# Two attention stages as one straight program each, with the row maxima sent by ScalarE's queue half a step ahead

**Trace summary.** How to read it: one execution, slowest core, us unless ns; L and a number is a source line. 1 busy time by engine, 2 the same in 40 slices (tenths; PEclk the granted TensorE clock), 3 DMA queues, 4 the chain that set the end, 5 groups by cost and what they waited for, 6 DMA issues and landing times. The chain is left out here.

```text
span 3168.0 us, 62539 instructions
## 1 busy us (share of the span) xinstructions
PE 2685.0 (85%) x22340; PEld 1376.8 (43%) x22404; DVE 2116.9 (67%) x6687; ACT 1702.1 (54%) x2375; POOL 478.0 (15%) x1074
## 2 busy tenths in 40 slices
PE   5865667664899958999899999999899989998678
PEld 4753455543799812333233323333333323332168
DVE  4435567653566457888688877888688868884056
ACT  4651334333466601666566666666566656666523
POOL 3541111111555410000000000000000000000043
PEclk9986888887899955999899999999899989999889
DMA  5567778774775452022112202220220221020184
GB/s 196 192 201 160 167 150 183 153 164 109 227 232 173 165 139 49 5 56 56 38 21 56 52 9 53 56 52 5 57 52 18 43 56 42 16 56 9 43 246 154
DMA packets 284615, 309.81 MB, mean 98 GB/s; under 512 B 124717, under 2 KB 236625, under 8 KB 284249
## 3 DMA queue, kind: packets, MB, share of 16 engines
q1 hardware_dynamic: 284280, 305.48, 38.0%
HBM read 199.45 MB, written 105.66 MB: 96 GB/s over the span
## 5 line engine op out<-in xcount | busy, mean ns | idle before, releaser
L985 ACT ACTIVATE causal_probs<-causal_s_bank 128x1024 f32<-128x1024 f32 (+3 forms) x1280 | 1090.6, 894 | 538.0 <-PE causal_s_bank L911 342.5
L1032 DVE TENSOR_REDUCE causal_part<-causal_m_bank 128x1 f32<-128x512 f32 x1536 | 1012.7, 686 | 182.2 <-PE causal_m_bank L954 171.9
L954 PE MATMUL causal_m_bank<-causal_KA,causal_QA 96*128 96x512 bf16 (+3 forms) x2560 | 820.2, 366 | 49.6 <-PEq L116 31.4
L911 PE MATMUL causal_s_bank<-causal_QA,causal_KA 99*128 99x512 bf16 (+3 forms) x2560 | 718.6, 352 | 59.3 <-issue 41.3
L938 PE MATMUL causal_o_bank<-causal_probs,causal_V 128*17 128x512 f32 (+3 forms) x5120 | 595.6, 537 | 0.4 <-ACT causal_probs L985 0.4
L1029 DVE CUSTOM_DVE_ANT_0 causal_junk<-causal_m_bank,causal_mask_q 128x128 bf16<-128x128 f32 (+3 forms) x1024 | 484.3, 483 | 148.1 <-PE causal_m_bank L954 148.1
L954 PEld LDWEIGHTS causal_m_bank<-causal_KA,causal_QA 96*128 96x128 bf16 x2560 | 213.1, 98 | 742.1 <-DVE causal_part L1032 343.4
L1021 DVE CUSTOM_DVE_ANT_0 window_junk<-window_m_bank,window_mask_q 128x192 bf16<-128x192 f32 x1024 | 295.0, 354 | 179.4 <-PE window_m_bank L951 174.9
L911 PEld LDWEIGHTS causal_s_bank<-causal_QA,causal_KA 99*128 99x128 bf16 x2560 | 244.3, 99 | 275.6 <-issue 60.2
L1054 POOL TENSOR_SCALAR causal_neg<-causal_top 128x16 f32<-128x16 f32 x64 | 16.2, 253 | 1676.3 <-DVE causal_top L1039 1676.3
L985 ACT ACTIVATE window_probs<-window_s_bank 128x1024 f32<-128x1024 f32 x128 | 130.7, 1023 | 234.3 <-PE window_s_bank L906 234.3
(11 more groups left out here) (152 smaller groups left out, 2856.7 us busy)
## 6 DMA issues: line engine op xcount, KB each, us to landing
window_QA<-q_parts SPq DMA_DIRECT2D x102, 256.0 KB, 4.8
window_KA<-k_parts SPq DMA_DIRECT2D x102, 256.0 KB, 6.4
causal_QA<-q_parts SPq DMA_DIRECT2D x102, 256.0 KB, 4.8
causal_KA<-k_parts SPq DMA_DIRECT2D x102, 256.0 KB, 6.6
window_V<-values SPq DMA_DIRECT2D x32, 544.0 KB, 7.3
q_parts<-first_parts SPq DMA_DIRECT2D x32, 384.0 KB, 2.8
k_parts<-first_parts SPq DMA_DIRECT2D x32, 384.0 KB, 3.8
q_parts<-middle_parts SPq DMA_DIRECT2D x32, 384.0 KB, 2.9
```

What stands on the lines that cost most here:

```text
L911: last = pe.matmul(bank[:, off:GW], KA[0:ROWS + PARTS, buf, j, PAD + kb * P:PAD + (kb + 1) * P], QA[0:ROWS + PARTS, buf, j, PAD + g * GW + ...
L954: last = pe.matmul(bank[:, 0:n], q_tile(t), KA[0:ROWS, buf, j, PAD + c * GW:PAD + c * GW + n], start=True, stop=True)
L985: act.activation(probs[:, n_pv % 2, 2 * half:2 * half + 2, off:GW], s_bank[:, n_half % 2, :, off:GW], ACT.Exp, scale=score_scale).then_inc ...
L1032: ins = dve.tensor_reduce(part[:, j, t, c:c + 1], bank[:, 0:n], AX, ALU.max)
```

**Starting point.**

- time, median of 3: 3160.97 us (3159.26 to 3164.11)
- profiled execution: 3169.8 us, its span 3168.0 us
- busy: TensorE, VectorE, ScalarE, GpSimd: 2685.0, 2116.9, 1702.1, 478.0 us
- causal exponentials (ScalarE): 1090.6 us in 1280 instructions
- causal maxima (VectorE): 1012.7 + 484.3 us
- banded maxima (VectorE): 295.0 us in 64 units
- mean DMA rate: 98 GB/s

**Reference program.**

```python
# banded
scores = jnp.einsum('bhnqd,bhnkd->bhnqk', qb, kw) * scale
scores = jnp.where(valid[None, None], scores, -jnp.inf)     # |key - query| <= 32
attn = jax.nn.softmax(scores, axis=-1)
out = jnp.einsum('bhnqk,bhnkd->bhnqd', attn, vw)
...
# causal
scores = jnp.einsum('bhqd,bhkd->bhqk', q, k) * DIM_K ** (-0.5)
scores = jnp.where(causal_mask[None, None], m_inf, scores)
attn = jax.nn.softmax(scores, axis=-1)
out = jnp.einsum('bhqk,bhkd->bhqd', attn, v)
```

**Change tried.** Loop and blocks are gone: all 16 steps of a stage are one block of straight code, with constant addresses and counting semaphores, and no barrier inside. Maxima run LEAD units ahead of the exponentials (20 of 40 units in the causal stage, 3 of 4 in the banded one) where they ran a whole step ahead. ScalarE issues the store of `low` right after its copy, and in the next slot, behind that slot's exponentials and the copy of the outputs, waits for the store and issues the fetch into QA. The operands of step 0 are loaded after the setup's barrier where they were loaded before it. What else the diff holds follows from the unrolling.

```diff
+    LEAD = 3 if windows else 20
+
     turn_at = [unit_of[group_jobs[g] - 1] + (1 if windows else 2) for g in range(QG)]
...
             @block.sync
             def _(sp):
-
-                load(sp, 0, 0, qk_in[0])
                 if windows:
...
-                sp.wait_ge(qk_in[0], 16 * ROW_LOADS)
...
+        def slots():
+
+            return [(n, (n - LEAD) // U, (n - LEAD) % U) for n in range(STEPS * U + LEAD + 2)]
+
+        def exp_at(k):
+            return 0 <= k < STEPS
+
+        def turned_in(n):
+
+            return [(k, g) for k in range(STEPS) for g in range(QG) if k * U + turn_at[g] == n]
+
+        def copied_in(n):
+
+            return [(k, g) for k in range(STEPS) for g in range(QG) if k * U + LEAD + last_unit[g] + 1 == n]
...
+        order = []
+        for n, k, u in slots():
+            todo = [(n // U, "job", i) for i in jobs_at[n % U]] if n < STEPS * U else []
+            after = min(2, (len(todo) + 1) // 2) if k >= 0 else 0
+            before = len(todo) - after
+            if exp_at(k):
+                order.append((k, "scores", (u, 0)))
+            order += todo[:(before + 1) // 2]
+            if exp_at(k):
+                order.append((k, "scores", (u, 1)))
+            order += todo[(before + 1) // 2:before]
+            if 0 <= n - LEAD - 1 < STEPS * U:
+                order.append(((n - LEAD - 1) // U, "values", (n - LEAD - 1) % U))
+            order += todo[before:]
+            order += [(x, "turn_top", g) for x, g in turned_in(n)]
...
             @block.sync
             def _(sp):
-                n_low = 0
-
-                def fetch(n):
-
-                    k, g = n // QG, n % QG
-                    sp.wait_ge(low_kept[n % LOWS], 16 * (n // LOWS + 1))
-                    sp.dma_start(QA[ROWS:ROWS + PARTS, max_buf[k], :, PAD + g * GW:PAD + (g + 1) * GW],
-                                 scr["low"][n]).then_inc(low_in[k][g], 16)
-
+                load(sp, 0, 0, qk_in[0])
+                sp.wait_ge(qk_in[0], 16 * ROW_LOADS)
+                load(sp, 1, 1, qk_in[1])
+                load_v(sp, 0, 0, v_in[0])
                 for n, k, u in slots():
...
-                    for _ in turned_in(n):
-
-                        sp.wait_ge(low_done, n_low + 1)
-                        sp.dma_start(scr["low"][n_low].rearrange("r j (t q) -> (r j t) q", t=TG),
-                                     low[:, n_low % LOWS, :]).then_inc(low_kept[n_low % LOWS], 16)
-                        if n_low:
-                            fetch(n_low - 1)
-                        n_low += 1
...
+                    if u == 0 and 0 < k < STEPS:
+
+                        sp.wait_ge(s_done, 2 * k * U)
+                        if k >= 2:
+                            sp.wait_ge(pv_done, (k - 1) * U)
+                    if u < 2 and 0 <= k < STEPS - 2:
+                        load(sp, k + 2, (k + 2) % BUFS, qk_in[(k + 2) % BUFS], operands=(u,))
+                    if u == 2 and 0 <= k < STEPS - 1:
+                        load_v(sp, k + 1, (k + 1) % BUFS, v_in[(k + 1) % BUFS])
...
             @block.tensor
...
-                    if half == 0 and k and u == last_unit.get(g - 1, -1) + 1:
-
-                        pe.wait_ge(low_in[k - 1][g], 16)
+                    if half == 0 and u == last_unit.get(g - 1, -1) + 1:
+
+                        pe.wait_ge(low_in[buf][g], 16 * arrivals(k))
...
             @block.scalar
             def _(act):
                 n_half = n_pv = 0
+
+                def fetch(n):
+
+                    k, g = n // QG, n % QG
+                    act.wait_ge(low_kept[n % LOWS], 16 * (n // LOWS + 1))
+                    act.dma_start(QA[ROWS:ROWS + PARTS, k % BUFS, :, PAD + g * GW:PAD + (g + 1) * GW],
+                                  scr["low"][n % (BUFS * QG)]).then_inc(low_in[k % BUFS][g], 16)
+
...
                         act.activation(o_sb[:, n // 2 % 2, n % 2 * GW:(n % 2 + 1) * GW], o_bank[:],
                                        ACT.Copy).then_inc(o_copied, 1)
+                    for k, g in turned_in(slot - 1):
+                        fetch(k * QG + g)
                     for k, g in turned_in(slot):
...
                         act.activation(low[:, n % LOWS, :], bank_of(k, "turn_top", g)[0:PARTS * HG * TG, 0:P],
                                        ACT.Copy).then_inc(low_done, 1)
+                        act.wait_ge(low_done, n + 1)
+                        act.dma_start(scr["low"][n % (BUFS * QG)].rearrange("r j (t q) -> (r j t) q", t=TG),
+                                      low[:, n % LOWS, :]).then_inc(low_kept[n % LOWS], 16)
...
-        with nc.Block() as block:
-            part_of_program([0], [((1, 1), (0, 0))], block, exp=False)
-        m.barrier_and_clear()
-
-        with nc.Fori(0, LOOPS) as i:
-            with nc.Block() as block:
-                part_of_program([BUFS * i + k for k in range(BUFS)],
-                                [(((BUFS * i + k + 2) % STEPS, (k + 2) % BUFS), (BUFS * i + k + 1, (k + 1) % BUFS))
-                                 for k in range(BUFS)], block)
-            m.barrier_and_clear()
-
-        with nc.Block() as block:
-            part_of_program([STEPS - 1], [None], block, maximum=False)
         m.barrier_and_clear()
```

More of the change, by code:

```diff
@@ L41 @@
 BUFS = 3
-LOOPS = (STEPS - 1) // BUFS
 Q_BLOCKS = [0, 1, 0, 1, 2, 0]
@@ L711, in attention_phase @@
         low_kept = [m.sem(f"low_kept{i}") for i in range(LOWS)]
-        low_in = [[m.sem(f"low_in{k}{g}") for g in range(QG)] for k in range(BUFS)]
+        low_in = [[m.sem(f"low_in{k}_{g}") for g in range(QG)] for k in range(BUFS)]
         out_done = [m.sem(f"out_done{i}") for i in range(2)]
@@ L724, in load @@
                 for i, part in enumerate(blocks):
-                    src = scr["qk"][which].rearrange("o h d p s -> (o h) d p s")[bass.ds(step * HG, HG), :, part, :]
+                    src = scr["qk"][which].rearrange("o h d p s -> (o h) d p s")[step * HG:(step + 1) * HG, :, part, :]
                     sp.dma_start(dst[i:ROWS:len(blocks), buf, :, PAD:PAD + S],
@@ L729, in load_v @@
         def load_v(sp, step, buf, arrived):
-            src = scr["v"].rearrange("s (t c) -> t s c", t=STEPS)[bass.ds(step, 1)]
+            src = scr["v"].rearrange("s (t c) -> s t c", t=STEPS)[:, step]
             for i, first in enumerate((0, WQ) if windows else (PAD,)):
@@ L735, in load_v @@
                 sp.dma_start(dst.rearrange("p u j c -> p u (j c)"),
-                             src[:, first:first + S].rearrange("o (u p) c -> p (o u) c", p=P)).then_inc(arrived, 16)
+                             src[first:first + S].rearrange("(u p) c -> p u c", p=P)).then_inc(arrived, 16)
         with nc.Block() as block:
@@ L775, in attention_phase @@
         m.barrier_and_clear()
[L777 to L825, removed]
@@ new lines, in slots, with arrivals @@
+        def slots():
[6 more added lines that the diff above has]
+            return [(k, g) for k in range(STEPS) for g in range(QG) if k * U + LEAD + last_unit[g] + 1 == n]
+        def arrivals(k):
+            return k // BUFS + 1
+        order = []
@@ new lines, in attention_phase, with bank_of, wait_bank @@
+        ring = [x for x in order if x[1] in ("job", "turn_top")]
+        place = {x: n for n, x in enumerate(ring)}
+        reads_before = {}
+        for n, x in enumerate(ring):
+            reads_before[n] = reads_before.get(n - 1, {"job": 0, "turn_top": 0}) | {
+                x[1]: reads_before.get(n - 1, {"job": 0, "turn_top": 0})[x[1]] + 1}
+        def bank_of(*use):
+            return m_bank[place[use] % M_RING]
+        def wait_bank(pe, *use):
+            n = place[use] - M_RING
+            if n >= 0:
+                what = ring[n][1]
+                pe.wait_ge({"job": m_free, "turn_top": low_done}[what], reads_before[n][what])
@@ L827, in _ @@
+        with nc.Block() as block:
             @block.sync
             def _(sp):
-                n_low = 0
-                def fetch(n):
-                    k, g = n // QG, n % QG
-                    sp.wait_ge(low_kept[n % LOWS], 16 * (n // LOWS + 1))
-                    sp.dma_start(QA[ROWS:ROWS + PARTS, max_buf[k], :, PAD + g * GW:PAD + (g + 1) * GW],
-                                 scr["low"][n]).then_inc(low_in[k][g], 16)
-                for n, k, u in slots():
[L840 to L850, removed]
-                    for _ in turned_in(n):
-                        sp.wait_ge(low_done, n_low + 1)
-                        sp.dma_start(scr["low"][n_low].rearrange("r j (t q) -> (r j t) q", t=TG),
-                                     low[:, n_low % LOWS, :]).then_inc(low_kept[n_low % LOWS], 16)
-                        if n_low:
-                            fetch(n_low - 1)
-                        n_low += 1
@@ L865, in _ @@
                             for j in range(HG):
-                                sp.dma_start(scr["out"].rearrange("(s j) d n -> s j d n", j=HG)[
```

(77 more changed lines are left out.)

**Outcome.** New time over old: 1.0041, so close to no change.

| | before | after |
|---|---|---|
| time, median of 20 runs each, side by side | 3163.14 us | 3177.36 us |
| ratio, 95% interval | | 1.0041 (1.0029 to 1.0053) |
| profiled execution, span | 3168.0 us | 3181.2 us |
| banded stage, first setup DMA to end of last output copy | 230.7 to 768.3 = 537.6 us | 231.2 to 882.5 = 651.3 us |
| causal stage, likewise | 1124.0 to 2984.1 = 1860.1 us | 1239.0 to 2998.6 = 1759.6 us |

Slower by 0.4%, where 113 us less were forecast. The small difference is the sum of two large ones: the causal stage gained 100.5 us, the banded stage lost 113.7 us, and 13.2 us is what the spans differ by.

A forecast was written before the change was run, and what follows sets the result against it. The prediction took TensorE as full inside causal steps and a banded unit as VectorE's work plus the fetch. Gains of 88 us causal and 25 us banded summed to 113, so 3161 - 113 = 3048 us, range 2985 to 3115.

The forecast's parts named there:

- maxima alone: Causal stage, start: the block computing only maxima shrinks to half a step, 43 instead of 88 us.
- exponentials alone: Causal stage, end: the block of only exponentials shrinks to half a step, about 40 instead of 80 us.
- five gaps out: Causal loop: gaps at the ends of five iterations, put at 18 us each, vanish; 90 us gained.
- half a step of overlap: Causal stage: half a step more runs with maxima and exponentials overlapped, costing 52 us.
- uneven units: Causal stage: units with few columns meet full ones with half a step's shift, costing 25 us.
- later first load: Causal stage: operands of step 0 load after the setup barrier, costing 10 us.
- the forecast's 104: Causal loop: a step inside costs about 104 us, a price an overlapped step should keep, with TensorE full.
- shifted units: Causal stage: units with few columns meet full ones at half a step's shift, 25 us lost.
- a unit is about 5 + 2 = 7 us: Banded stage: VectorE's work plus the fetch on its own queue make 7 us, against 6.9 without the gap.
- the banded forecast: Banded stage: gaps go (50 us), the fetch stands behind the output copy; 25 us credited after the later first load.
- The rival that was named: Banded fetches land after 5 us behind operand loads, units take 10 us, about 3220 us; slower in all 0.08.

**Why the prediction was wrong.**

The forecast was 113 us less: 88 in the causal stage and 25 in the banded one. Measured were 100.5 us less in the causal stage and 113.7 us more in the banded one, 0.4% more in all.

**The main cause of the measured outcome.** In the banded stage the fetch of a query group's maxima is issued on ScalarE at the end of one unit and needed at the head of the next, since the maxima run only 3 of 4 units ahead. So scores, exponentials, copy of the outputs, fetch and its landing form one cycle for each of 64 units, 9.47 us long, while VectorE has 4.6 us of work in a unit (296.60 us over 64). With one unit more of lead (4, as much as the kernel before had), and nothing else changed, TensorE's wait for fetched maxima fell from 224.8 to 13.6 us, the exponentials, first to last, from 596.5 to 368.4 us, and the kernel from 3177.4 to 2951.3 us, 0.9316 of the kernel before (0.9290 to 0.9341).

**Causal stage: right in mechanism, near in the sum, with some luck.** Term by term, from the traces:

| | forecast | measured |
|---|---|---|
| maxima alone | 88 to 43 us | 94.0 (1148.0 to 1242.0) to 39.1 us (1265.6 to 1304.6) |
| exponentials alone: last maximum on VectorE to last output copy | 80 to 40 us | 94.0 (from 2890.1) to 42.6 us (from 2955.9) |
| between these: five gaps out, half a step of overlap and uneven units in | 90 - 52 - 25 = 13 us gained | 1648.1 to 1651.3 us: 3 lost |
| later first load | 10 us lost | setup to first maxima 24.0 to 26.6 us: 2.6 lost |
| sum | 88 us gained | 101 us gained |

Less time alone at both ends is where the gain came from, as forecast: 106 us there, against 85. The middle gave nothing, against 13, and the first load cost less: the terms erred both ways and partly made up for each other. In the middle the loop with its five gaps took as long as 15.5 steps of straight code. A straight step costs 1651.3 / 15.5 = 106.5 us, against the forecast's 104 plus 25 us of shifted units over the stage, or 105.6. With 20 units of lead TensorE waited 1.7 us for fetched causal maxima in the whole stage.

**The step that failed: "a unit is about 5 + 2 = 7 us".** The forecast priced a banded unit as VectorE's work, 5 us, plus the fetch, 2 us. That is right in form, a cycle with the fetch in it, but both terms are those of a unit that nothing disturbs.

- The 2 was 3.90 us. Of 64 fetches 36 let the scores start 2.3 to 2.7 us after their issue, and 28 took 3.2 to 8.9 us, beside operand loads. The forecast took "2 to 3" for an own queue, with no row behind it; the only row, a store in 4.7 us, said more. Without the operand loads of steps 3 to 15 the mean fell to 2.48 us. With all loads, but on SyncE's queue, where the fetch is issued in one order with them, it was 2.54, and the fetch was issued 1.9 us later. So late landings came with the loads beside which ScalarE's queue issues. The Trainium skill, "DMA: Bandwidth & Descriptors", section "Issuing engines are not separate DMA queues", says that DMAs issued by different engines run on the same 16 DMA engines and interleave; the trace agrees, since with the fetch on ScalarE's queue 28 of 64 still came late beside SyncE's loads.
- The 5 was 5.55 us. It was VectorE's busy time, rounded up; but in a closed cycle the length of the chain counts: scores, jobs between them, exponentials, products with V, copy. This length went with TensorE's granted clock. The four matmuls of 512 columns that add the band's mask to a unit's scores tell the rate: in 21 of 63 units all four took 0.38 to 0.39 us, and scores to fetch took 4.5 us in the mean; in 22 units all four took 0.59 us or more, and it took 6.5 us. Each of these 22 came after a fetch of 4.8 to 8.9 us and 4.4 us or more in which TensorE stood idle; none of the 21 waited longer than 2.3 us. The other 20 lie between, at 5.6 us. Without the operand loads 55 of 63 units ran at the quick rate, at the same 4.5 us (three of the four matmuls are recorded there). The unit that starts at 570.43, after an idle wait of 6.33 us, and the one at 579.25, after 1.99 us, in the columns of stretches (the clock is the third number from the end; 0.61 is mostly the lower of its two levels, 1.00 the upper):

```profile
570.40:576.90 6.50, 6.46 (x115) 5.03 (x116) 3.30 (x23) 2.09 (x3) 0.00 (x0) 0.61 0.39 69
579.20:583.80 4.60, 4.33 (x114) 3.25 (x115) 3.26 (x23) 2.07 (x3) 0.64 (x3) 1.00 0.42 72
```

Together 9.47 us instead of 7, some 2.5 us on each of 64 units, 158 us: this is slightly more than the 139 us between the banded forecast and the measured loss. Without the operand loads a unit took 7.10 us, so the 7 was the price of an undisturbed unit; what the forecast left out is that a late fetch is paid in full, and that TensorE runs slower behind it.

**The rival that was named** (the fetch keeps landing late, after 5 us, every unit takes 10 us, about 3220 us) came near in length: 9.47 us a unit. Its mechanism is half of what was measured: 28 fetches came late, not all, and the rest of the length came with the clock. Being slower got 0.08 in all although the trace before showed what this rival needs: TensorE already waited 62.9 us for fetched maxima, with a whole step of lead. A change that takes lead from a wait that is already there, and puts the fetch behind more work, deserved the larger share.

**Rivals that fell as sole causes.** Late landing: with a lead of 4 the stores landed at 5.5 us, later than the 2.9 of the kernel after, and TensorE hardly waited; without operand loads all 64 waits stayed, 136.7 us. ScalarE's queue: with store and fetch on SyncE's queue again, at a lead of 3, the kernel took 3210.7 us. Unrolling: the kernel with a lead of 4 is the same straight program. Issuing the fetch before the unit's exponentials gave 3072.3 us, but ScalarE then waited 231.7 us for stores to land, so order on the engine alone doesn't replace the missing unit.

What stays open: the clock was not changed alone, so that it lengthens the chain is read from units of two traces and not from a run of its own. What ScalarE's queue is worth at a lead of 4, where ScalarE waits 77.9 us for stores to land, wasn't tried.

**What to carry to other kernels.**

A value that goes out to DRAM and back needs a lead, in units, of the whole chain: work up to its issue, store, fetch, and the late landings among them. If the consumer is the next unit, the trip becomes a cycle and its latency is paid every time, though no engine and no queue is full; an engine's busy time then is no measure of the unit's length, and one unit of lead can be worth more than all else in the change (here 3177.4 us with 3 units and 2951.3 with 4). When a change shortens a lead, look in the old trace for waits on that transfer: if it has any, price the shorter lead with the slow landings, not with the quick ones, and the work behind a long wait at the lower clock if the old trace shows one there.

**What the runs showed of the hardware.**

- A 12 KB store to DRAM landed in 2.0 us (median) where the banded stage moved 36 GB/s, 2.9 us at 122 GB/s and 5.5 us at 198 GB/s, on the same queue of ScalarE; in the causal stage it took 1.4 us. The traffic alone doesn't decide it: on SyncE's queue, in one order with the loads, it was 1.8 us at 116 GB/s. The Trainium skill, "DMA: Bandwidth & Descriptors", section "Latency and other measured facts", says that a lighter load on HBM makes the fixed cost of a DMA smaller; the three medians of ScalarE's queue agree in direction.
- With store and fetch on SyncE's queue the scores started 2.54 us (mean) after the fetch's issue, at most 5.76, on ScalarE's 3.90, at most 8.88; but the fetch was issued 1.9 us later on SyncE's, where it also stood behind the next store.
- After an idle wait of 6.19 us a mask matmul of 512 columns took 0.61 us, after one of 1.86 us 0.39; the granted clock over these two units was 0.61 and 1.00.
